# Last differential attention: the order of the second pass and of the first pass's second pair within a step

## The diff under test

TensorE's list of one step is put in another order: strip 3 of the second pass comes right behind strip 2, and the first pass's second pair comes behind both. The other engines' lists, the banks and the waits of each instruction stay.

```diff
                         pass2(b, g, st, 0, turn)
                         pass2(b, g, st, 1, turn)
                         if at is not None:
                             pass1(at, ahead, st, 0, its)
                         pass2(b, g, st, 2, turn)
+                        pass2(b, g, st, 3, turn)
                         if at is not None:
                             pass1(at, ahead, st, 1, its)
-                        pass2(b, g, st, 3, turn)
```

## The computation

```python
q = rope((x @ Wq).reshape(b, s, 32, 4)).transpose(0, 2, 1, 3) * scaling
k = rope((x @ Wk).reshape(b, s, 32, 4)).transpose(0, 2, 1, 3)
v = (x @ Wv).reshape(b, s, 16, 8).transpose(0, 2, 1, 3)
scores = jnp.einsum('bhqd,bhkd->bhqk', q, k)
probs = jax.nn.softmax(scores, axis=-1).reshape(b, 16, 2, s, s)
w = probs[:, :, 0] - lam * probs[:, :, 1]
attn = jnp.einsum('bhqk,bhkd->bhqd', w, v)
...                                  # rms norm, scale, Wo
```

## The kernel as it stood

| | |
|---|---|
| time, median of three runs | 4555.06 us (4546.22 to 4557.76) |
| the profiled execution's own time | 4558.24 us |
| its span | 4556.5 us |
| first to last start of the second pass's matmuls (line 1110) | 2733.6 to 3571.0 us |
| VectorE busy, 3050 to 3150 us | 79.50 of 100 us |
| ScalarE busy, 3050 to 3150 us | 69.31 of 100 us |
| TensorE busy, 3050 to 3150 us; granted clock | 80.89 of 100 us; 0.98 |
| VectorE's maxima, line 1330 | x512, 603.0 us, mean 1220 ns |
| ScalarE's exponentials, line 1281 | x1024, 538.3 us, mean 603 ns |

### One profiled run, no edit

The page is one execution under the profiler, slowest core; times in us unless marked ns, Lnnn a source line. Parts: engine busy times, 40 slices in busy tenths (PEclk is TensorE's granted clock), DMA queues, the critical chain, the costliest instruction groups (busy, mean ns, idle before and its releaser), DMA issues. The chain is left out here.

```text
span 4556.5 us, 69961 instructions
## 1 busy us (share of the span) xinstructions
PE 3855.5 (85%) x24474; PEld 1543.7 (34%) x24474; DVE 3092.8 (68%) x4838; ACT 2747.3 (60%) x4403; POOL 1580.4 (35%) x1117
## 2 busy tenths in 40 slices
PE   5677877777969999997999958888888788999997
PEld 0122222224424444443444422222222234444443
DVE  6899999995646664554555558877788366666664
ACT  7999999994235553225222226666777556666664
POOL 7999999992022310000000001122110033333331
PEclk9999999997979999998999979999999689999999
DMA  1222233333232314321433310111110132222221
GB/s 67 44 43 39 52 59 59 59 59 65 66 61 43 57 22 114 102 64 57 142 98 103 93 37 24 24 24 25 35 31 6 55 74 68 70 68 70 70 71 38
DMA packets 225119, 268.86 MB, mean 59 GB/s; under 512 B 94952, under 2 KB 134248, under 8 KB 223984
## 3 DMA queue, kind: packets, MB, share of 16 engines
q1 hardware_dynamic: 223792, 263.32, 24.7%
q10 hardware_dynamic: 960, 0.79, 0.1%
HBM read 164.63 MB, written 36.45 MB: 44 GB/s over the span
## 5 line engine op out<-in xcount | busy, mean ns | idle before, releaser
L1604 POOL TENSOR_TENSOR a_dmg<-a_d_pad 128x1856 f32<-128x1856 f32 (+3 forms) x256 | 1002.8, 3970 | 37.1 <-PE PS L1711 21.9
L1281 ACT ACTIVATE a_probs<-PS 128x512 f32<-128x512 f32 x1024 | 538.3, 603 | 298.6 <-PE PS L1110 298.4
L1330 DVE TENSOR_REDUCE a_mx<-PS 128x2 f32<-128x1024 f32 x512 | 603.0, 1220 | 127.6 <-PE PS L1097 119.1
L1913 DVE SCALAR_TENSOR_TENSOR a_bond<-a_a_pad,a_pos,PS 128x512 f32<-128x512 f32 (+3 forms) x1024 | 665.6, 715 | 0.3 <-PE PS L1711 0.3
L321 ACT ACTIVATE m_silu<-PS 128x512 f32<-128x512 f32 x344 | 205.4, 597 | 634.0 <-PE PS L251 634.0
L1793 ACT ACTIVATE a_dmg<-a_dmg,w_a 128x1856 f32<-128x1856 f32 (+3 forms) x256 | 489.6, 1912 | 3.6 <-POOL a_dmg L1604 3.5
L1785 ACT ACTIVATE a_bond<-a_bond 128x1856 f32<-128x1856 f32 (+3 forms) x256 | 466.7, 1823 | 27.3 <-DVE a_bond L1913 26.2
L412 DVE TENSOR_TENSOR m_prod<-m_silu,PS 128x512 f32<-128x512 f32 x344 | 236.5, 687 | 313.4 <-PE PS L255 311.7
L1711 PE MATMUL PS<-a_bond,w_a 128*32 128x480 f32 (+3 forms) x2048 | 286.5, 633 | 124.4 <-ACT a_bond L1785 110.7
L1711 PE MATMUL PS<-a_dmg,w_a 128*32 128x480 f32 (+3 forms) x2048 | 279.0, 618 | 130.9 <-ACT a_dmg L1793 130.4
L251 PE MATMUL PS<-X,w_m 128*128 128x512 f32 x688 | 354.8, 597 | 0.0
(11 more groups left out here) (290 smaller groups left out, 6317.4 us busy)
## 6 DMA issues: line engine op xcount, KB each, us to landing
f_swap<-f_crossed SPq DMA_DIRECT2D x512, 64.0 KB, 2.0
m_spread<-scratch SPq DMA_DIRECT2D x152, 192.0 KB, 3.0
m_spread<-scratch SPq DMA_DIRECT2D x208, 128.0 KB, 3.0
scratch<-a_probs SPq DMA_DIRECT2D x64, 256.0 KB, 11.1
f_v_even<-f_v SPq DMA_DIRECT2D x128, 128.0 KB, 2.3
strip_scratch<-a_parts SPq DMA_DIRECT2D x96, 128.0 KB, 2.3
m_spread<-scratch SPq DMA_DIRECT2D x48, 256.0 KB, 5.0
m_spread<-scratch SPq DMA_DIRECT2D x144, 64.0 KB, 2.9
```

What stands on the lines that cost most here:

```text
L1281: act.activation(probs[:, step % RING, j, :], PS[:, 4 + v % 3, :], ACT.Exp)\
L1330: dve.tensor_reduce(mx[:, g % 2, tt, 2 * pr:2 * pr + 2], PS[:, bank:bank + 2, :], AX, ALU.max, negate=True).then_inc(maxed.sem, 1)
L1604: return pool.tensor_tensor(dmg[:, n % RING, :, t0:], later, own, ALU.subtract)
L1913: m = dve.scalar_tensor_tensor(bond[:, n % RING, c, t0:], a_pad[:, g, d + t0:d + T], pos[:, d:d + 1], PS[:, OWN + g, t0:], ALU.add, ALU.su ...
```

## Forecast, written ahead of the run

The ring of TensorE and ScalarE was taken to bound the plain step, 2.47 us, with VectorE nearly as tight. 56 x 3 x 0.22 = 37 us, less a quarter, 28 us slower: 4583 us, between 4562 and 4602.

## Timing with the edit

Run time went up by 2.3%.

| | before | changed |
|---|---|---|
| time, median (5 runs each) | 4555.06 us (4546.22 to 4561.16) | 4650.30 us (4648.30 to 4680.57) |
| ratio to before, 95% interval | | 1.023 (1.0197 to 1.0263) |
| the profiled execution: time, span | 4558.24, 4556.5 us | 4680.57, 4678.8 us |
| its mean granted clock of TensorE | 0.94 | 0.912 |
| second pass's matmuls, first to last start | 2733.6 to 3571.0 us | 2731.3 to 3693.5 us |

The changed kernel is slower by 95 us, 3.4 times the forecast of 28. In the profiled executions the second pass takes 837.4 us before and 962.2 after: 124.8 us more, against 122.3 us for the whole execution. So the whole difference arises in this attention.

What follows compares the result with a forecast made beforehand.

Steps and rivals of the forecast that it cites:

- the forecast of 28: Whole kernel: 28 us slower, from 37 us on the plain steps less a quarter for steps at VectorE's pace.
- The sum: Plain steps of the groups not crowded: 56 x 3 x 0.22 = 37 us, less a quarter, 28 us.
- the longer ring: TensorE and ScalarE handing work to each other: the moved pair makes a plain step 2.69 us instead of 2.47.
- Strip 3 can't start earlier: Second pass: strip 3 needs the bank the first exponential frees, so the change cannot start it earlier.
- The rival: Pair's 54.8 us wait for VectorE moves behind strip 3; half gained gives 4528 us; faster by over 0.3%: chance 0.08.
- The moved pair adds one matmul on strip 3's rows to the ring: Between strip 3 and the probability-value matmuls: one matmul must follow on strip 3's rows, about 0.22 us per plain step.
- VectorE gets the second scores when its first maximum ends: In a plain step: second scores arrive at about 1.75 us, so VectorE doesn't starve further.
- the wait for VectorE hides the pair: One step of four turns the maxima and waits there for VectorE; that wait hides the addition.
- Of 64 groups some 56 are not crowded: Groups of four steps without the batch's other work: 56 times three steps times 0.22 us, 37 us.
- a quarter for steps at VectorE's pace: Taken off the 37 us for steps that go at VectorE's pace, leaving 28 us.

## Looking back

### Why the prediction was wrong

The prediction was 4583 us, between 4562 and 4602. The changed kernel took 4650.3 us. The direction was right, and so was what the change adds to a plain step at full clock. (A plain step is one that neither turns the maxima nor carries a batch's other work.) The sum left out a second cause, which is some two thirds of the loss. The main cause of the measured 95 us is TensorE's clock: in the plain steps of the changed order it can stay at half once it has fallen, for over 100 us at a time. That is some 65 of the 95 us. The rest is the longer ring, in which TensorE and ScalarE hand work to each other once a step: 25 to 28 us when these kernels are compared at the same clock.

- **Strip 3 can't start earlier, as its wait is for ScalarE's first exponential.** Right. It started 1.16 us into the step before and 1.15 after. The rival was a faster kernel, because the pair's wait for VectorE no longer stands ahead of strip 3. That wait fell from 54.8 to 0.7 us, and no gain shows.
- **The moved pair adds one matmul on strip 3's rows to the ring, 0.22 us to a plain step.** Right at full clock: the period of a group went from 10.49 to 11.14 us, which is 0.22 us for each of three steps. The Trainium skill says in "TensorE: Matmul & The Clock Gate", Part 3, "The mechanism", that matmuls on different row groups of the array overlap. This trace agrees: the pair's first matmul starts with strip 3's (2986.46 and 2986.45 us). With the old order, and strip 3's matmul issued twice, the period was 11.14 us too, and the kernel took 4594.25 us against 4558.33.
- **VectorE gets the second scores when its first maximum ends, so it doesn't starve further.** Half right. The two maxima of a step do follow each other without a gap. But VectorE waits ahead of the first of them: its 104 waits for these scores came to 95.1 us before (2750 to 3560 us), and its 236 waits to 203.5 us after (2750 to 3650 us), as the ring now sets the step.
- **In the step that turns the maxima, the wait for VectorE hides the pair.** Right: with the changed order in those steps alone the kernel took 4554.42 us, 0.9987 of before (0.9970 to 1.0004).
- **Of 64 groups some 56 are not crowded by a batch's other work; 56 times three steps times 0.22 us is 37 us, less a quarter for steps at VectorE's pace, 28 us.** The 28 is close to the ring's measured part, but by luck. In the profiled execution before, only 32 of the 63 periods from one group's addition of the maxima to the next are plain ones of 10.5 to 10.6 us. At 0.65 us they give 21 us, and the crowded groups add less: one of 11.55 us became 11.98. The quarter has no counterpart, as the 0.65 us is the full three times 0.22. So too many groups and too much taken off made up for each other.
- **The step that failed: the sum prices every plain step by rows at full clock, and has no term for TensorE's clock.** The profiled execution before is at half clock for 547 us, the changed one for 823 (twice one less the mean clock, times the span), and nearly all of the added time lies in this attention, whose mean clock went from 0.96 to 0.82. A plain step of the changed kernel takes 2.60 to 2.68 us at full and 4.20 us at half clock. Both kernels lose the clock at the same place in their work, near 2975 and 2980 us, behind a wait for ScalarE. The old order had it back within 15 us; the changed one went on at half beyond 3085 us.

How the 95 us divide is shown by runs on both sides. With the same longer step and a pair computed a second time in the old place, the clock came back, and the kernel took 4591.03 us: 59 us faster than the changed kernel, and 33 slower than before. What a us at half clock costs is read from runs of one kernel. Between the changed kernel's own runs, 107 us more at half clock (823 against 716) cost 32 us (4680.57 against 4648.53), or 0.3 us for each, and a straight line fitted to the 23 runs of the kernel before gives 0.32.

With 0.3, the parts are these. The median run of the changed kernel has a mean clock of 0.918, which is 762 us at half clock, 215 more than before: 65 us. Three kernels have a longer ring and a clock near that of before: the pair computed twice, strip 3's matmul issued twice, and the first exponential 0.2 us later. They were slower by 33, 36 and 34 us, but also had 15, 36 and 26 us more at half clock, worth 5, 11 and 8 us. That leaves 28, 25 and 26 us for the ring. 65 and 28 are 93, where 95 were measured.

By the Trainium skill, "TensorE: Matmul & The Clock Gate", section "Terms", time at half clock costs half of itself, which would be 108 us here, an estimate. The runs' 0.3 is lower. A plain step of the changed kernel loses 1.52 of its 4.20 us at half clock, or 0.36, since ScalarE's exponentials, which strip 3 and the values' matmuls wait for, take 0.6 us each at either clock.

What exactly holds the clock down is only partly settled. It isn't the order in the crowded groups: with the changed order in groups 2 to 7 alone the kernel took 4646.01 us. A longer ring as such has a small part at most: the old order with the first exponential 0.2 us later took 4596.56 us, though its step at half clock was 3.95 us and not 4.20, and its clock over the second pass was 0.89 where the kernel before had 0.94 and the changed one 0.80. It isn't the empty wait ahead of strip 3 alone: with that wait left as it is, and one matmul of the pair issued twice beside it, the kernel took 4620.04 us. Adding matmul work to the changed step brought the clock back, partly with one matmul and nearly in full with two that also fill the wait. A kernel in the old order whose step is 4.20 us at half clock with no added matmul was not tried, so it stays open whether the order or the length of the step at half clock is what counts.

### What to carry to other kernels

Ahead of moving independent matmuls within a step, ask what TensorE does in the wait that they leave: work that fills a wait is free, and behind the last wait of a ring it costs its full length. Then ask the same question for steps at half clock, and look in the trace for the places where the clock already falls and how soon it comes back. A kernel that recovers quickly may stop doing so when the same matmuls are put in another order, and here that cost twice as much as the ring. Compare the mean clock of both kernels over the stage before any explanation is taken from single steps. And count the plain groups in the trace: here some 32 had the plain period, where the sum took 56.

### What the runs showed of the hardware

TensorE stayed at 1.2 GHz while the profile showed it busy nearly all the time: 78.64 of 85 us (93%) from 3000 to 3085 us in the changed kernel. The kernel with the first exponential later was less busy in such a stretch, 8.78 of 10 us (88%), and its clock came back after some 41 us. The kernel that computes the pair twice was as busy as the changed one, 9.39 of 10 us, and came back after some 20 us. So in these runs the busy share of the profile doesn't tell whether the clock comes back.

The clock goes with much of the difference between runs of one kernel. The 23 runs of the kernel before go from 4543.6 us at a mean clock of 0.944 to 4573.91 us at 0.936. The changed kernel's five are three at 4648 to 4650 us (0.918 to 0.923) and two at 4678 and 4681 us (0.911 and 0.912). The slowest and the second fastest of the five are 107 us apart at half clock, which is about one of its long stretches.
